# The second piece of x turned and copied ahead of the branch, zero products as steps of their own, values by bit on VectorE

### Which function is being tuned?

```python
x = hidden_states                                        # 16 x 512 x 128, 2 sequences a core
x = x + attn_a(layernorm(x))                             # 16 heads of 8, hashed mask
x = x + ffn(layernorm(x)); x = x + attn_b(layernorm(x)); x = x + ffn(layernorm(x))

def attn_a(x):
    qk, v = x @ qk_w.T + qk_b, x @ v_w.T + v_b           # q and k are the same
    scores = qkh @ qkh.T / sqrt(8)
    same = (Q @ hash_a >= 0)[:, None] == (P @ hash_a >= 0)[None, :]   # one bit of a query, one of a key
    probs = softmax(scores + where(same, 0, -10000))     # P holds the key's norm over the longest of its head
    return probs @ vh
# ffn: token-shift mix, r = sigmoid(xr W_r), k = relu(xk W_k)^2, r * (k W_v);  attn_b: causal, one head of 128
```

### Which lines change?

The second piece is turned and copied as the last step of COMMON. WARM_MORE goes from 1 to 2, and zero products stand behind the first turn and behind the first projection. The six zero products inside steps go; the 13 steps `fill` stay, at other places. The clearing of the pads of `v_aug` moves ahead of the branch on GpSimd. For the first sequence VectorE writes the values by both bits, in two instructions; for the second the bits stay on two engines. The orders of all engines are new; below the diff shows how they start, and leaves out the rest.

```diff
-WARM_UP, WARM_MORE = 7, 1
+WARM_UP, WARM_MORE = 7, 2
-COMMON = [("pre_norm", 0), ("pre_xn", 0), ("pre_norm", 1), ("pre_turn", 0), ("pre_xn", 1), ("pre_proj", 0)]
-FILL = {"pre_sel 0": 1, "pv 0": 1, "c_turn 4": 2, "pre_n2 0": 1, "pre_sel 1": 1}
+COMMON = [("pre_norm", 0), ("pre_xn", 0), ("pre_norm", 1), ("pre_turn", 0), ("pre_xn", 1), ("pre_proj", 0), ("pre_turn", 1)]
...
 TENSOR_ORDER = """
-pre_norm:0 pre_xn:0 pre_norm:1 pre_turn:0 pre_xn:1 pre_proj:0 fill:0 pre_turn:1 pre_sel:0 fill:1 fill:2 pre_proj:1
-pair:0.0 pair:0.1 pre_v:0 pre_sel:1 pre_sel:2 pre_n2:0 pair:1.0 pair:1.1 pre_turn:2 pre_long:0 c_form pair:2.0
-pre_len:0 pair:2.1 pre_sel:3 pre_proj:2 pair:3.0 pair:3.1 pre_v:1 pv:0.0 pair:4.0 pair:4.1 evac:0 pv:0.1 store:0 pv:1.0
...
+pre_norm:0 pre_xn:0 pre_norm:1 pre_turn:0 pre_xn:1 pre_proj:0 pre_turn:1 fill:0 fill:1 pre_proj:1 pre_sel:0 store:0
+pre_v:0 pair:0.0 pair:0.1 pre_sel:1 pre_sel:2 pre_n2:0 fill:2 pair:1.0 pre_long:0 c_form pair:1.1 pre_sel:3 pre_turn:2
+pair:2.0 pair:2.1 pre_len:0 pre_proj:2 pair:3.0 pair:3.1 pre_v:1 pair:4.0 pair:4.1 pv:0.0 pv:0.1 pv:1.0 pv:1.1 pair:5.0
...
 VECTOR_ORDER = """
-pre_norm:0 pre_xn:0 pre_norm:1 pre_turn:0 pre_xn:1 pre_proj:0 pre_turn:1 hash_sums pre_sel:0 pre_norm:2 pre_proj:1
-pre_v:0 pre_dot:0 pre_xn:2 pre_sel:1 pre_n2:0 hash_weights pre_sel:2 pre_long:0 pre_turn:2 c_form pre_len:0 pre_bits:0
-pre_sel:3 pre_proj:2 pre_v:1 evac:0 comb:0 fold comb_total:0 pre_n2:1 pre_dot:1 comb_rec:0 comb_ctx:0 evac:1 pre_long:1
-comb_add:0 comb:1 comb_total:1 pre_len:1 comb_rec:1 pre_bits:1 comb_ctx:1 comb_add:1 f_norm:F1.0 f_aggr:F1.0 evac:2
...
+pre_norm:0 pre_xn:0 pre_norm:1 pre_turn:0 pre_xn:1 pre_proj:0 pre_turn:1 hash_sums hash_weights pre_proj:1 pre_sel:0
+pre_v:0 pre_norm:2 pre_dot:0 pre_sel:1 pre_n2:0 pre_sel:2 pre_xn:2 pre_long:0 c_form pre_turn:2 pre_len:0 pre_sel:3
+pre_bits:0 pre_v:1 pre_proj:2 pre_n2:1 pre_dot:1 evac:0 evac:1 comb:0 comb_total:0 comb_rec:0 fold comb_ctx:0
+comb_add:0 comb:1 comb_total:1 comb_rec:1 comb_ctx:1 pre_long:1 comb_add:1 f_norm:F1.0 evac:2 pre_len:1 f_aggr:F1.0
...
 SCALAR_ORDER = """
-pre_norm:0 pre_xn:0 pre_norm:1 pre_turn:0 pre_xn:1 pre_proj:0 pre_sq:0 pre_sel:0 pre_proj:1 pair:0.0 pre_sq:1 pre_v:0
-pre_sel:1 pair:0.1 pre_sel:2 pair:1.0 pair:1.1 pair:2.0 pair:2.1 pre_sel:3 pair:3.0 pair:3.1 pre_proj:2 pair:4.0
-pair:4.1 pre_sq:2 pair:5.0 pair:5.1 pair:6.0 pair:6.1 pair:7.0 pre_v:1 pair:7.1 pair:8.0 pair:8.1 pair:9.0 pair:9.1
...
+pre_norm:0 pre_xn:0 pre_norm:1 pre_turn:0 pre_xn:1 pre_proj:0 pre_turn:1 pre_sq:0 pre_proj:1 pre_sel:0 pre_sq:1 pre_v:0
+pair:0.0 pre_sel:1 pre_sel:2 pair:0.1 pair:1.0 pair:1.1 pre_sel:3 pair:2.0 pair:2.1 pair:3.0 pair:3.1 pre_proj:2
+pair:4.0 pair:4.1 pre_v:1 pair:5.0 pair:5.1 pre_sq:2 pair:6.0 pair:6.1 pair:7.0 pair:7.1 pair:8.0 pair:8.1 pair:9.0
...
 POOL_ORDER = """
-pre_norm:0 pre_xn:0 pre_norm:1 pre_turn:0 pre_xn:1 pre_proj:0 hash_weights pads pre_norm:2 pre_bits:0 v_bias:0
-f_norm:F1.0 pre_bits:1 f_norm:F1.1 v_bias:1 c_norm:0 f_norm:F1.2 c_xn:0 c_norm:1 c_norm:2 f_norm:F1.3 f_norm:F1.4
-f_norm:F2.0 c_xn:1 c_norm:3 c_xn:2 c_norm:4 f_norm:F2.1 f_norm:F2.2 c_xn:3 c_xn:4 f_norm:F2.3 f_norm:F2.4 add:F2.0
...
+pre_norm:0 pre_xn:0 pre_norm:1 pre_turn:0 pre_xn:1 pre_proj:0 pre_turn:1 hash_weights v_bias:0 pre_norm:2 pre_bits:1
+v_bias:1 f_norm:F1.0 f_norm:F1.1 sq:F1.0 c_norm:0 f_norm:F1.2 c_norm:1 c_norm:2 c_xn:0 c_xn:1 c_xn:2 f_norm:F1.3
+f_norm:F1.4 c_norm:3 f_norm:F2.0 c_xn:3 c_norm:4 f_norm:F2.1 c_xn:4 f_norm:F2.2 f_norm:F2.3 f_norm:F2.4
...
-    order = COMMON + [("pre_turn", 1), ("hash_weights",), ("hash_sums",), ("fold",), ("c_form",)]
+    order = COMMON + [("hash_weights",), ("hash_sums",), ("fold",), ("c_form",)]
...
             last.then_inc(N.xn_ready, 1)
 
+        def values_by_both_bits(b):
+
+            for half, ready in enumerate((HA.v_aug_ready, HA.v_aug_rest)):
+                ts = slice(half * T // 2, (half + 1) * T // 2)
+                both = v_aug[:, b, ts, :, 0:VW].rearrange("p t h (k n) -> p (t h) k n", k=2)
+                values = vd[:, b, ts].rearrange("p t (h i) -> p (t h) i", h=HEADS)
+                nc.vector.tensor_tensor(both[:, :, :, 0:DH], values.unsqueeze(2).broadcast_to((P, T // 2 * HEADS, 2, DH)),
+                                        both[:, :, :, DH:DH + 1].broadcast_to((P, T // 2 * HEADS, 2, DH)), ALU.mult).then_inc(ready, 2)
+
...
                     nc.gpsimd.tensor_tensor(x_all[:, b], x_all[:, b], attn_in[:, ATTN_VB:ATTN_VB + D].unsqueeze(1).broadcast_to((P, T, D)),
                                             ALU.add).then_inc(HA.biased, 1)
-                elif name == "pads":
-                    nc.gpsimd.memset(v_aug[:, :, :, :, VW:32].rearrange("p k t h n -> p (k t h) n"), 0.0).then_inc(pads_ready, 1)
                 elif name == "pre_bits":
                     b = step[1]
 
...
             last.then_inc(N.turned, 1)
 
-        def keep_busy(step, bank):
-
-            for _ in range(FILL.get(" ".join(map(str, step)), 0)):
-                nc.tensor.matmul(bank, warm[:, 0:P], warm[:], start=True, stop=True)
-
         def tensor_steps(pe, plan, order):
             for step in order:
                 name = step[0]
...
-                    keep_busy(step, to)
...
-                        keep_busy(("pv", g), to)
...
                     dve.wait_ge(HA.ones_ready, b + 1)
                     dve.wait_ge(HA.v_ready, 2 * (b + 1))
-                    values_by_bit(nc.vector, b, 0)
+                    if b == 0:
+                        values_by_both_bits(b)
+                    else:
+                        values_by_bit(nc.vector, b, 0)
                 elif name == "evac":
                     g = step[1]
                     i, qs = GROUPS[g]
...
+            nc.gpsimd.memset(v_aug[:, :, :, :, VW:32].rearrange("p k t h n -> p (k t h) n"), 0.0).then_inc(pads_ready, 1)
...
             nc.tensor.matmul(banks[0:1, 3, 0:P], bound_rows[:, 1:2], ident[:], start=False, stop=True).then_inc(bound_summed, 1)
             tensor_steps(pe, plans["bounded"], COMMON[:5])
             warm_up(WARM_MORE)
-            tensor_steps(pe, plans["bounded"], COMMON[5:])
+            tensor_steps(pe, plans["bounded"], COMMON[5:6])
             warm_up(WARM_MORE)
+            tensor_steps(pe, plans["bounded"], COMMON[6:])
             path(pe, tensor_steps, lambda plan: plan.order)
 
         @block.vector
```

More of the change, by code:

```diff
@@ L115 @@
 TENSOR_ORDER = """
-pre_norm:0 pre_xn:0 pre_norm:1 pre_turn:0 pre_xn:1 pre_proj:0 fill:0 pre_turn:1 pre_sel:0 fill:1 fill:2 pre_proj:1
-pair:0.0 pair:0.1 pre_v:0 pre_sel:1 pre_sel:2 pre_n2:0 pair:1.0 pair:1.1 pre_turn:2 pre_long:0 c_form pair:2.0
-pre_len:0 pair:2.1 pre_sel:3 pre_proj:2 pair:3.0 pair:3.1 pre_v:1 pv:0.0 pair:4.0 pair:4.1 evac:0 pv:0.1 store:0 pv:1.0
-pv:1.1 pv:2.0 store:1 pair:5.0 pair:5.1 pv:2.1 pv:3.0 pv:3.1 pair:6.0 pv:4.0 pair:6.1 pv:4.1 pair:7.0 pv:5.0 pv:5.1
-pv:6.0 pair:7.1 pair:8.0 pre_n2:1 comb:0 pair:8.1 pv:6.1 pair:9.0 pv:7.0 pair:9.1 pv:7.1 pair:10.0 pv:8.0 pair:10.1
@@ new lines @@
+pre_v:0 pair:0.0 pair:0.1 pre_sel:1 pre_sel:2 pre_n2:0 fill:2 pair:1.0 pre_long:0 c_form pair:1.1 pre_sel:3 pre_turn:2
+pair:2.0 pair:2.1 pre_len:0 pre_proj:2 pair:3.0 pair:3.1 pre_v:1 pair:4.0 pair:4.1 pv:0.0 pv:0.1 pv:1.0 pv:1.1 pair:5.0
+pair:5.1 pv:2.0 pv:2.1 pv:3.0 pv:3.1 pair:6.0 pair:6.1 pre_n2:1 pair:7.0 pv:4.0 evac:0 pair:7.1 pv:4.1 pv:5.0 pair:8.0
+pv:5.1 pair:8.1 pv:6.0 pair:9.0 comb:0 pair:9.1 pv:6.1 pair:10.0 pv:7.0 pv:7.1 pair:10.1 pair:11.0 pv:8.0 pv:8.1
+pair:11.1 pv:9.0 evac:1 pair:12.0 pv:9.1 pair:12.1 pv:10.0 pair:13.0 pv:10.1 pre_long:1 comb:1 pair:13.1 pair:14.0
@@ new lines @@
+pv:11.0 pv:11.1 pv:12.0 pair:14.1 store:1 pre_len:1 pair:15.0 pv:12.1 pv:13.0 pair:15.1 pv:13.1 pv:14.0 pair:16.0
+evac:2 pair:16.1 pv:14.1 pv:15.0 evac:3 pv:15.1 pair:17.0 comb:2 pair:17.1 pv:16.0 pair:18.0 pv:16.1 pair:18.1 pv:17.0
+pair:19.0 comb:3 f_turn:F1.0 pair:19.1 pv:17.1 pair:20.0 pv:18.0 pv:18.1 pair:20.1 pair:21.0 store:2 pv:19.0 pv:19.1
+pair:21.1 pv:20.0 evac:4 pv:20.1 pair:22.0 f_k:F1.0 comb:4 evac:5 pair:22.1 pair:23.0 pv:21.0 pv:21.1 pair:23.1
+f_turn:F1.1 f_r:F1.0 pair:24.0 pv:22.0 pv:22.1 pair:24.1 pv:23.0 pv:23.1 pair:25.0 pair:25.1 f_v:F1.0 f_r:F1.1 comb:5
@@ new lines @@
+f_k:F1.1 pair:26.0 pair:26.1 pv:24.0 pv:24.1 pv:25.0 pv:25.1 pair:27.0 store:3 pair:27.1 pv:26.0 pv:26.1 f_v:F1.1
+c_turn:0 pair:28.0 pair:28.1 f_turn:F1.2 c_v:0 c_q:0 evac:6 pv:27.0 pv:27.1 pair:29.0 pair:29.1 f_k:F1.2 f_r:F1.2
+pair:30.0 c_score:0.0 comb:6 f_v:F1.2 c_score:0.1 pair:30.1 pair:31.0 pv:28.0 pv:28.1 pv:29.0 pair:31.1 pv:29.1 pv:30.0
+pv:30.1 pv:31.0 pv:31.1 c_pturn:0.0 c_turn:1 c_turn:2 comb:7 c_v:1 c_q:1 c_pturn:0.1 c_v:2 c_score:1.2 c_score:1.3
+c_q:2 f_turn:F1.3 c_pv:0.0 fill:3 c_pv:0.1 c_pturn:1.2 f_turn:F1.4 f_k:F1.3 c_score:2.0 f_r:F1.3 f_k:F1.4 f_v:F1.3
@@ L136 @@
+c_score:2.1 c_pturn:1.3 f_r:F1.4 f_v:F1.4 c_pv:1.2 fill:4 c_turn:3 c_pv:1.3 c_q:3 f_turn:F2.0 c_pturn:2.0 c_v:3
```

(49 more changed lines are left out.)

### What does the profiler show before the change?

One profiled execution on the slowest core, in us unless ns is written; L12 is line 12 of the kernel. 1 busy time (PEld: TensorE's weight loads), 2 busy tenths in 40 slices (PEclk: granted clock), 3 DMA queues, 4 the chain that ended last, 5 costly groups with the idle time before them and its releaser, 6 DMA issues.

```text
span 118.3 us, 3198 instructions; the slowest of 8 cores (116.4 to 118.3 us)
## 1 busy us (share of the span) xinstructions
PE 111.0 (94%) x1116; PEld 62.3 (53%) x1116; DVE 84.1 (71%) x340; ACT 88.4 (75%) x152; POOL 24.9 (21%) x40
## 2 busy tenths in 40 slices
PE   5999999999999999799997999999999998999980
PEld 2345762643633433343353364474577896678740
DVE  2657998522096298777177896979799999998940
ACT  4224995999999998799986898799466883595610
POOL 4263301800000004200060204002203164243300
PEclk9999995999999999999999999999999999999999
DMA  2791611063730000000000000000000000000140
GB/s 64 190 176 67 220 48 51 0 222 86 184 90 3 6 0 0 6 0 0 6 0 0 3 6 0 6 0 0 6 0 0 0 3 6 3 0 0 47 136 14
DMA packets 4852, 4.86 MB, mean 41 GB/s; under 512 B 480, under 2 KB 4576, under 8 KB 4832
## 3 DMA queue, kind: packets, MB, share of 16 engines
q1 hardware_dynamic: 4832, 4.62, 14.4%
HBM read 2.78 MB, written 1.84 MB: 39 GB/s over the span
## 4 chain that ended last, share of the span: by engine, by line
issue 38%; PE 31%; DVE 16%; POOL 6%; ACT 4%; DMA 2%; DVEq 0%; POOLq 0%
PE banks L787 4%; DVE xn L608 4%; PE banks L680 3%; PE banks L768 3%; POOL v_aug L616 3%; ACT e_buf L1031 3%; PE banks L696 2%; POOL rstd L601 2%; PE banks L817 2%; PE banks L832 2%; PE banks L839 2%; PE banks L891 2%; DMA x_all<-x 2%; DVE prob L1315 2%; DVE stats L1056 2%
## 5 line engine op out<-in xcount | busy, mean ns | idle before, releaser
L1031 ACT ACTIVATE e_buf<-banks 128x1024 f32<-128x1024 f32 x64 | 61.2, 1042 | 6.8 <-PE banks L768 6.5
L787 PE MATMUL banks<-e_buf,v_aug 128*32 128x256 f32 x512 | 34.9, 386 | 0.0
L601 POOL TENSOR_TENSOR rstd<-mean_var,minus_half 128x2 f32<-128x2 f32 (+2 forms) x18 | 12.5, 693 | 77.1 <-DVE mean_var L1063 77.1
L768 PE MATMUL banks<-q,k 32*128 32x256 f16 x256 | 21.4, 277 | 0.4 <-ACT e_buf L1031 0.3
L787 PEld LDWEIGHTS banks<-e_buf,v_aug 128*32 128x32 f32 x512 | 13.0, 109 | 12.5 <-issue 6.7
L768 PEld LDWEIGHTS banks<-q,k 32*128 32x128 f16 x256 | 6.9, 93 | 18.4 <-ACT e_buf L1031 10.9
L608 DVE TENSOR_SCALAR xn<-x_all,mean_var,rstd 128x128 f32<-128x128 f32 x32 | 12.6, 430 | 3.5 <-POOL rstd L601 3.5
L680 PE MATMUL banks<-ident,xn 128*128 128x128 f32 x32 | 7.4, 307 | 2.3 <-DVE xn L608 1.5
L1214 DVE COPY u_sb<-banks 128x512 f32<-128x512 f32 x8 | 5.4, 679 | 5.6 <-PE banks L787 5.6
L1056 DVE BATCH_NORM_STATS2 stats<-x_all 128x6 f32<-128x128 f32 x32 | 7.8, 283 | 1.1 <-DMA x_all<-x 0.9
L680 PEld LDWEIGHTS banks<-ident,xn 128*128 128x128 f32 x32 | 4.0, 150 | 5.5 <-issue 3.3
(11 more groups left out here) (151 smaller groups left out, 179.0 us busy)
## 6 DMA issues: line engine op xcount, KB each, us to landing
k<-halves_dram SPq DMA_DIRECT2D x5, 128.0 KB, 3.0
q<-halves_dram SPq DMA_DIRECT2D x5, 128.0 KB, 3.1
halves_dram<-hi SPq DMA_DIRECT2D x2, 256.0 KB, 2.3
halves_dram<-lo SPq DMA_DIRECT2D x2, 256.0 KB, 2.7
rest_in<-w_rest SPq DMA_DIRECT2D x1, 448.5 KB, 6.1
out<-x_all SPq DMA_DIRECT2D x3, 128.0 KB, 2.0
x_all<-x SPq DMA_DIRECT2D x2, 128.0 KB, 2.8
x_all<-x SPq DMA_DIRECT2D x1, 256.0 KB, 5.2
```

What stands on the lines that cost most here:

```text
L601: nc.gpsimd.tensor_tensor(rstd[:, N.i, b, tiles], mean_var[:, N.i, b, tiles, 1], minus_half[:, 0:len(ts)], ALU.pow).then_inc(N.pow_ready, 1)
L768: last = nc.tensor.matmul(s_buf[pair][:, h, r * u.width:(r + 1) * u.width], k16[own, u.b, q, (kt0 + r) * P:(kt0 + r + 1) * P], q16[own, u. ...
L787: last = nc.tensor.matmul(to[32 * h:32 * h + 32, at * u.width:(at + 1) * u.width], v_aug[:, u.b, kt, q * HQ + h, :], e_buf[:, n % E_BUFS, ...
L1031: nc.scalar.activation(e_buf[:, n % E_BUFS, 2 * pair:2 * pair + 2, :], s_buf[pair], ACT.Exp, scale=SCALE_A / SPLIT ** 2).then_inc(HA.exp_d ...
```

### How fast was the old version?

| | |
|---|---|
| time, median of 3 runs | 119.67 us (119.61 to 120.26) |
| the profiled execution: its time, span of its slowest core | 120.23 us, 118.3 us |
| spans of the 8 cores | 116.4 to 118.3 us |
| mean granted TensorE clock: slowest core (core 3); the others | 0.986; 0.999 to 1.000 |
| busy on core 3: TensorE, ScalarE, VectorE, GpSimd | 111.0, 88.4, 84.1, 24.9 us |
| the 64 exponentials: busy, mean | 61.2 us, 1042 ns |

### What did the forecast say?

It took the set-up chain, then TensorE and ScalarE together, as the limit. Front -0.3, zero products -0.5 and values by bit +0.1 gave -0.7 us: 119.0 us, range 118.0 to 120.3.

### Did it help?

The kernel now needs 2.5% less time.

The changed kernel takes 116.59 us (median of 4 runs, 116.46 to 117.58); the kernel before took 119.64 us in 4 runs on the same chip. The ratio is 0.975, with a 95% interval of 0.970 to 0.980: 3.05 us or 2.5% faster. I had forecast 119.0 us, with a range down to 118.0.

The account below looks back on a forecast made before the run.

Parts of the forecast that it names:

- the front: Set-up before the exponentials: earlier second projection and later first exponential, with -0.3 us left over in the sum.
- the stretch from 26 to 60 us: Behind the set-up: TensorE and ScalarE together the limit, busy 33.06 and 31.97 of 34 us; only an earlier start helps.
- the -0.5 us for the earlier second projection: Set-up on TensorE: second projection starts at 10.1 instead of 10.59 us, so -0.5 us for what hangs on it.
- The delay of the first projection: Set-up: one more zero product ahead of the first projection delays it by an estimated 0.4 us.
- The first exponential: Set-up on ScalarE: starts about 0.9 us later than 11.60 us, made up by work done meanwhile; the two together count 0.
- the -0.3 us left over for the front: Set-up: the rest of the -0.5 us for the second projection, counted as gain beyond the first exponential's delay.
- Values by bit: First sequence, VectorE alone: about 2.5 us, first half ready about 0.3 us later, mostly hidden: 0 to +0.2 us.
- The -0.5 us for three of them in busy stretches: Six zero products inside steps go; three in busy TensorE stretches give -0.5 us, those in waits nothing.
- The way to slower: Exponentials' later start not made up and thinned zero products let the set-up clock fall: 120.5 us; chance of slower 0.26.

### Why was the prediction wrong?

The main cause of the 3.05 us is the new order of the stretch with the exponentials, not the set-up. With the new set-up and the old order behind it the kernel took 119.48 us against 119.70 before (ratio 0.999, 0.996 to 1.002). With only the tail's old order put back, cores at full clock ended at 114.73 us, against 114.29 changed and 116.79 before. So about 2.0 of their 2.5 us need the new order between the set-up and the last product with the values, and about 0.5 us that of the tail. The new order was not run with the old set-up, so whether it needs the new one is open. The way of the forecast, faster, came true, but not by its reasons: the front, from which it drew a gain, gave none.

- **The step that failed: the sum had no term for the orders behind the set-up.** It took the stretch from 26 to 60 us, limited by TensorE and ScalarE together, for a floor that only an earlier start could move, and drew -0.7 us from the front and the zero products. But TensorE's 33.06 of 34 us left 0.94 us idle, and 0.92 of them were one stop that a new order could take away; a second stop, of 0.63 us, lay just behind that window. On cores at full clock they stand at 45 and 61 us, and ScalarE had 6.8 us of idle time ahead of its exponentials in all. At each a turn stood in TensorE's queue ahead of score products, and waited for VectorE: at the first for its normalisation, at the second for the product that VectorE did behind one. Changed, both stops are gone, ScalarE's idle time is 2.6 us, and the stretches of eight exponentials around them are 0.58 and 1.00 us shorter on cores at full clock.
- **The first product with the values.** It stood ahead of the scores of the fifth group of heads and waited for the values by hash bit: for GpSimd's part of them before, and for VectorE's where the old order followed the new set-up. Changed, the scores go first. Putting that one step back in the changed kernel cost 1.4 us (118.00 against 116.59 us). On cores at full clock it cost 0.92 us: 0.77 right there and 0.3 in a set-up that ended later for a reason not known, less 0.16 in the tail. What remains of the 1.4 lies in the slowest cores; in three of the four runs some cores had a mean clock of 0.985. The other way round, in the old order, the same step moved (together with one of GpSimd's) gave only 0.2 us there. The forecast mentioned the values, but not what stood behind them.
- **The set-up: the -0.5 us for the earlier second projection.** It was read from a core whose clock rose late, where that projection starts at 10.59 us. On cores at full clock it starts at 9.20 us before and at 9.15 after, in the median: no gain. The delay of the first projection, forecast as 0.4 us, was 0.39 us (6.34 to 6.73 us). The first exponential came 1.4 us later (10.47 to 11.85 us), not 0.9, and by the eighth nearly all was made up (+0.16 us): that the two cancel was right, the -0.3 us left over for the front was not.
- **Values by bit.** I took 2.5 us for VectorE alone, twice its 1.23 us for one bit. It took 1.30 us. The 1.23 us had been measured beside GpSimd, and VectorE did the same work for the second sequence in 0.76 us when GpSimd was idle. The Trainium skill ("GPSIMD Engine Reference", 1. Specifications) says that the two engines share their SBUF interfaces and contend when VectorE has two SBUF inputs or runs in a 2-port mode; by that rule, the traces agree: 0.29 us for a two-input addition alone, 1.26 us beside GpSimd.
- **Zero products.** The -0.5 us for three of them in busy stretches isn't borne out for one: the one at the first product with the values filled a wait. The two in the tail are, with the tail's whole order, worth about 0.5 us; their removal alone wasn't tried, so their own share is open.
- **The way to slower** was that the clock would fall in the set-up. It didn't in the profiled execution, which has 0.996 to 1.000 on all cores. In one of the other three runs, of 117.58 us, three cores have a mean clock of 0.985; where it fell isn't known. One zero product fewer at both places left the full-clock cores as they were (114.12 us) and gave 117.26 us over the runs, too near to 116.59 us to be told apart.

What stays open: how the 1.6 us around the two turns divide between the place of the turns, VectorE's order and GpSimd's. In the old order, taking GpSimd's work from beside the second normalisation won 0.85 us there, but each partial edit cost as much elsewhere: with the turns later alone, cores at full clock ended 0.6 us later, and GpSimd's work earlier made a stop of 2.1 us ahead of the first turn.

### What carries over to other kernels?

Where each engine works through a list in its order, look in the timeline for the instruction that waits and ask what ready work stands behind it. In a stretch with TensorE 97% busy nearly all of the idle 3% was one stop of 0.92 us. Mend all lists together and check the pair VectorE and GpSimd for overlap: in the old order, moving one or two steps mostly moved the stop. Read the rows of a forecast from a core at full clock, and look at all cores before calling a chain typical.
